# Pairwise field products: the last store of the last tile in five transfers of 35, 35, 35, 21 and 2 rows

### Which function is being tuned?

```python
v_i = feature_emb[:, idx_i, :]          # first field of each pair
v_j = feature_emb[:, idx_j, :]          # second field of each pair
proj = jnp.einsum('bpe,pfe->bpf', v_i, W)
return proj * v_j                       # (4096, 496, 64)
```

### What was edited?

In the last tile the seventh store is issued as five transfers, each of its own rows, one after the other on the same queue; they count on a semaphore of their own. The final waits follow: place 2 waits for one store less, and SP waits for the five transfers. All other stores stay as they were.

```diff
+        LAST_SLICES = [(0, 35), (35, 70), (70, 105), (105, 126), (126, 128)]
+        last_slices_stored = sem("last_slices_stored")
...
-                    sp.dma_start(out[bass.ds(t * P, P), a:a + n], stage_of(k)).then_inc(stored[STORE_PLACE[k]], 16)
+                    if last and k == STORES - 1:
+                        for first_row, end_row in LAST_SLICES:
+                            sp.dma_start(out[t * P + first_row:t * P + end_row, a:a + n],
+                                         stage_of(k)[first_row:end_row, :]).then_inc(last_slices_stored, 16)
+                    else:
+                        sp.dma_start(out[bass.ds(t * P, P), a:a + n], stage_of(k)).then_inc(stored[STORE_PLACE[k]], 16)
...
             for place in range(PLACES):
-                sp.wait_ge(stored[place], 16 * STORES_AT[place] * TILES)
+                sp.wait_ge(stored[place], 16 * (STORES_AT[place] * TILES - (place == STORE_PLACE[-1])))
+            sp.wait_ge(last_slices_stored, 16 * len(LAST_SLICES))
```

### What did one profiled run look like?

One profiled execution on the slowest core, in us unless ns is written; L12 is line 12 of the kernel. 1 busy time (PEld: TensorE's weight loads), 2 busy tenths in 40 slices (PEclk: granted clock), 3 DMA queues, 4 the chain that ended last, 5 costly groups with the idle time before them and its releaser, 6 DMA issues.

```text
span 1339.4 us, 13212 instructions
## 1 busy us (share of the span) xinstructions
PE 1271.5 (95%) x5504; PEld 655.8 (49%) x5504; DVE 1177.3 (88%) x1504; ACT 66.8 (5%) x65; POOL 0.7 (0%) x6
## 2 busy tenths in 40 slices
PE   7999999999999999999999999999999999999994
PEld 3555444545545544545554454545445444454552
DVE  5999888988988989899898998989988988998994
ACT  0000000000000000000000000000000000000000
POOL 0000000000000000000000000000000000000000
PEclk9999999999999999999999999999999999999997
DMA  9999999999999999999999999999999999999997
GB/s 393 423 431 432 425 431 427 421 433 426 421 429 425 419 429 425 424 424 410 432 423 419 426 421 424 425 419 423 419 419 433 425 425 426 398 428 420 417 408 337
DMA packets 39227, 562.89 MB, mean 420 GB/s; under 512 B 4480, under 2 KB 4864, under 8 KB 10496
## 3 DMA queue, kind: packets, MB, share of 16 engines
q1 hardware_dynamic: 34560, 528.50, 93.6%
q10 hardware_dynamic: 4608, 33.56, 6.0%
HBM read 41.94 MB, written 520.09 MB: 420 GB/s over the span
## 4 chain that ended last, share of the span: by engine, by line
PE 52%; DMA 40%; DVE 6%; issue 0%; ACT 0%; DVEq 0%
DMA out<-stage 40%; PE slot L249 29%; PE slot L257 21%; DVE stage L295 6%; PE slot L214 3%; DMA x_rows<-x 1%; ACT x_turned L192 0%; DVEq L293 0%; DVEq L107 0%
## 5 line engine op out<-in xcount | busy, mean ns | idle before, releaser
L295 DVE TENSOR_TENSOR stage<-slot,x_rows 128x512 f32<-128x512 f32 (+15 forms) x1504 | 1177.3, 853 | 145.9 <-PE slot L249 95.3
L249 PE MATMUL slot<-w,x_turned 64*128 64x512 f32 (+5 forms) x2624 | 1077.2, 538 | 39.8 <-DVE stage L295 38.2
L257 PE MATMUL slot<-w,x_turned 64*128 64x512 f32 (+3 forms) x2368 | 971.8, 540 | 0.6
L257 PEld LDWEIGHTS slot<-w,x_turned 64*128 64x128 f32 x2368 | 396.9, 189 | 415.4 <-DVE stage L295 260.6
L249 PEld LDWEIGHTS slot<-w,x_turned 64*128 64x128 f32 x2624 | 416.6, 188 | 217.1 <-DVE stage L295 165.1
L192 ACT ACTIVATE x_turned<-slot 128x1024 f32<-128x1024 f32 x64 | 65.5, 1023 | 1228.7 <-PE slot L214 1228.7
L214 PE MATMUL slot<-identity,x_rows 128*128 128x128 f32 x512 | 70.8, 282 | 8.7 <-DMA x_rows<-x 8.7
L214 PEld LDWEIGHTS slot<-identity,x_rows 128*128 128x128 f32 x512 | 55.5, 142 | 32.0 <-issue 28.2
L192 ACT ACT_TABLE_LOAD x1 | 1.3, 1283 | 1.2 <-PEq L316 1.2
L181 POOL TENSOR_SCALAR_AFFINE_SELECT identity<-identity 128x128 f32<-128x128 f32 x1 | 0.3, 292 | 0.2 <-POOL identity L179 0.2
L179 POOL MEMSET identity<- 128x128 f32 x1 | 0.2, 204 | 0.3 <-POOLq L316 0.3
## 6 DMA issues: line engine op xcount, KB each, us to landing
out<-stage SPq DMA_DIRECT2D x32, 3776.0 KB, 18.9
out<-stage SPq DMA_DIRECT2D x32, 3264.0 KB, 18.9
out<-stage SPq DMA_DIRECT2D x32, 2752.0 KB, 17.1
out<-stage SPq DMA_DIRECT2D x32, 2240.0 KB, 19.5
out<-stage SPq DMA_DIRECT2D x32, 1728.0 KB, 18.4
out<-stage SPq DMA_DIRECT2D x32, 1216.0 KB, 17.0
x_rows<-x ACTq DMA_DIRECT2D x32, 1024.0 KB, 12.0
out<-stage SPq DMA_DIRECT2D x32, 896.0 KB, 18.2
```

The source lines that it names most:

```text
L249: done = nc.tensor.matmul(even_slot[:, col:col + cols], x_turned[0:EMBED, i // 2, :], w[0:EMBED, wcol:wcol + cols], start=True, stop=True)
L257: done = nc.tensor.matmul(odd_slot[:, col:col + cols], x_turned[EMBED:P, i // 2, :], w[EMBED:P, wcol:wcol + cols], start=True, stop=True)
L295: done = nc.vector.tensor_tensor(stage_of(k)[:, a:a + n], slot[:, col:col + n], x_rows[:, buffer, j * EMBED:j * EMBED + n], MULT)
```

### How long did it take before?

| | |
|---|---|
| time, median of 3 runs | 1341.73 us (1341.45 to 1341.78) |
| the profiled execution's own time | 1341.27 us |
| its span | 1339.4 us |
| TensorE (PE) busy | 1271.5 us, 95% |
| VectorE (DVE) busy | 1177.3 us, 88% |
| DMA queue of the stores and of W, share of 16 engines | 93.6% |
| mean DMA rate | 420 GB/s |
| mean granted TensorE clock | 0.981 |

### What was predicted before the run?

The prediction took one lagging DMA engine in the queue of stores to bound the end. With the laggard spared, the end moves from 1338.9 to 1336.7, 2.2 us less, and extra issues cost nothing: 1339.5 us, range 1338.7 to 1341.6.

### Faster or slower?

New time over old: 1.0028, so close to no change.

The kernel became slower by 3.6 us: 1345.24 us median (1345.10 to 1345.55, 10 runs) against 1341.62 us (1341.31 to 1341.83, 10 runs). The ratio is 1.0028, 95% interval 1.0019 to 1.0037. The profiled execution took 1345.1 us.

The account below looks back on a forecast made before the run.

Parts of the forecast that it names:

- The bound where the change acts: At the kernel's end neither TensorE nor VectorE bounds it; the queue of stores does, with one lagging DMA engine of 16.
- 35 and 21 rows run on seven engines, two rows on two: Last store: without a factor 16, slices of 35 and 21 rows use seven engines, 18 rows each, 19 with two single rows.
- If the laggard is not among them: Last store: a laggard outside the seven engines stops with the store before, at 1336.7 instead of 1338.9, 2.2 us less.
- The strongest way to the other side: Last store: the laggard is one of the seven and takes 11 rows more, 2.8 us, so 1344.5 us; slower: chance 0.10.
- The seven are done by 1335, or 1336.3 at the latest: Last store: 10 or 11 more rows, 2.5 to 2.8 us, end about 1335, or 1336.3 for the second-slowest engine, before 1336.7.
- forecast gain of 2.2 us: Kernel's end moves from 1338.9 to 1336.7, giving 1339.5 us, a gain of 0.16%; faster: chance 0.16, within 0.2%: 0.74.
- Four more issues of 0.33 us each: Issuing the last store: four more issues of 0.33 us each end by 1325, before the queue runs dry, and cost nothing.

### Why was the prediction wrong?

The prediction was 1339.5 us, 2.2 us less than before; measured was 1345.24 us, 3.6 us more.

**Main cause.** One of the 16 DMA engines lags at the end of the kernel, 4.8 us behind the next and 6.2 to 6.4 us behind the rest in the trace before, and alone sets the end. 35 and 21 rows go to only seven engines, and the laggard is one of them. It got 5 + 5 + 5 + 3 = 18 rows of the last store instead of 8. Ten rows of 0.27 us are 2.7 us. That share, and not the number of transfers, is what the runs show:

```
last store                              laggard's rows   time, us   its last row ends (trace)
one transfer of 128                     8                1341.38    1338.72
five of 32, 32, 32, 16, 16              8                1342.11    1339.40
five of 21, 21, 7, 7, 2 (70 left out)   8                1342.09    1339.21
two of 119 and 9                        18               1344.33    1341.53
five of 35, 35, 35, 21, 2 (the change)  18               1345.24    1342.39
two of 68 and 60                        4                1340.54    1337.73
```

With five transfers, going from 8 rows to 18 costs 3.1 us (1342.11 to 1345.24); with one or two, 3.0 us (1341.38 to 1344.33; 2.8 us when each is taken against the kernel before as measured beside it). Five transfers instead of one add 0.7 us with 8 rows on the laggard, and five instead of two 0.9 us with 18. These two are small beside the intervals of the runs (about 0.1% each way, 1.3 us), and the kernel with one transfer ran on another chip than the one with five even ones; they are less sure than the 3 us.

**The bound where the change acts: right.** TensorE and VectorE had long ended, and the end was one engine's queue of stores. VectorE ended 1.5 us later in the trace after (1324.7 against 1323.2), and that didn't hold the laggard up: from 1331 on it moved row after row without a gap and reached its rows of the last store only at 1336.7.

**35 and 21 rows run on seven engines, two rows on two: right.** 30 small packets stood where 16 had been. The Trainium skill, "DMA: Bandwidth & Descriptors", section "Why a DMA increments its semaphore by 16 and not by 1", says that a transfer runs on the largest number of engines up to 16 that divides its row count, and that each of them posts one increment. The packet counts of all runs agree: 16 more small packets for each even slice after the first, none more for 119 and 9 rows (7 + 9), 3 more for 68 and 60 (4 + 15), 14 more for 21, 21, 7, 7 and 2.

**"If the laggard is not among them": this is the step that failed.** The prediction turned that condition into its likeliest case, while no row of before could say which engine lagged. The trace after shows the laggard with 18 rows, none of the two-row transfer: it is among the seven and not among the first two. A run with transfers of 7, 6, 5, 4, 3 and 2 rows left it three rows, so it is the fifth in order, if transfers go to the first engines of a list. A run with 68 rows on the first four engines and 60 on fifteen fits: the laggard had four rows, so it is not among the first four, and the time was 1340.54 us. The prediction pointed to the same page of the Trainium skill, which says, under "Latency and other measured facts", that engines 7 and 15 are usually slower than the others, and, in "Why a DMA increments its semaphore by 16 and not by 1", that a transfer on a hardware queue uses the lowest-numbered engines. Taken together these would leave the laggard out, and the measurement decides against it: counted from zero it is engine 4 here, if the numbers go as the page says. The page itself gives a reason for caution: its best guess at the cause of slow engines 7 and 15 is marked "SWDGE-specific", for transfers whose descriptors are written by software, while the stores here run on a queue that the profile calls hardware_dynamic.

**The strongest way to the other side: the mechanism was right, the size 0.7 us short.** It gave 1344.5 us for a laggard among the seven, with 11 rows more at 0.25 us, 2.8 us. Measured was 1345.24 us. The rows were 10 at 0.27 us, 2.7 us, so this term was nearly right by two small errors that cancel; what it left out was slow rows. The laggard's last row ended 4.0 us later than before, of which ten rows are 2.7 us, two rows that took 0.99 and 0.37 us instead of 0.27 are 0.8, and a start 0.5 us later is the rest. The two other kernels with five transfers and eight rows on the laggard had one slow row on it as well, and both took 0.7 us more than one transfer of 128: with five even transfers a row of the last store took 0.71 us, and with 21, 21, 7, 7 and 2 the last row of the store before took 1.06 us instead of 0.52. Two transfers with 18 rows had no slow row of the last store on the laggard and took 1344.33 us, close to the 1344.5 us. What makes rows slow is not shown.

**"The seven are done by 1335, or 1336.3 at the latest": too early as well.** Of the other six engines in the trace after, the last was done at 1338.5, since some of their rows took 0.4 to 1.35 us. So the forecast gain of 2.2 us needed more than a laggard outside the seven: 1338.5 is about where the laggard's last row had ended before (1338.4), which would leave no gain. That case itself was not run. The sum of rows was sound for the last of these engines where slow rows were few: with 119 and 9 rows, also ten rows more on each of the seven, it was done at 1336.6. With 68 and 60 rows, 13 rows more on each of the first four engines, the last of the four was done at 1337.5; the second-slowest engine, done at 1333.9 with one transfer, would be so at 1337.4 with 13 rows of 0.27 us more.

**"Four more issues of 0.33 us each": wrong in size, and not what cost the time.** Back to back they took about 1.2 us each, and the last began at 1328.8 instead of by 1325. The DMA share was still 0.90 from 1328 to 1330, so the queues were not dry. Five even transfers had the same slow issues and took 3.1 us less than the changed kernel; that leaves them at most the 0.7 us by which that run was above one transfer.

### What carries over to other kernels?

When the end of a kernel is one lagging DMA engine, count how many rows of the last transfers fall to that engine; each moves the end by its own time, 0.27 us for 7 KB here. A row count without the factor 16 can crowd the rows on a few engines (35 rows on seven, 68 on four), so which engine lags has to be known first, and a small run with transfers of 7, 6, 5, ... rows reads it off if it is one of the first seven. Taking rows off the laggard pays only until the next engine ends last: with 68 and 60 rows that one ended 0.2 us before it. A condition that no row of the profile supports belongs in the chances of both sides, not in the likeliest case.

### What did the runs show of the hardware that was not expected?

- Transfers issued back to back on SyncE's queue took 1.2 us each to issue, whether they ran on seven engines or on 16 (medians 1170 and 1214 ns); those before the last store took 332 ns, where a wait for VectorE stood between them.
- Rows of 7,168 bytes usually took 272 ns, but at the end of the kernels with slices single ones took up to 1.47 us with slices on seven engines, up to 1.07 us with slices spread evenly over 16, and up to 1.05 us with slices on four and fifteen. In the kernel with one transfer of 128 rows none of the last rows was slow. Why was not tested.
- The delay grows over the kernel. In the trace before, the last row of the 1216 KB store ended 1.2 us after the ninth row from the end in the first tile, 5.5 to 8.3 us after it from the thirteenth tile on and 4.7 us in the last; an engine has eight of these rows, so this is about the distance of the last engine from the next. What makes one engine slower is open.
